# Edge steps of a graph network: the fourth tile's join ahead of the softplus inputs' products, and the dots' add ahead of the second weighing

### Which function is being tuned?

```python
pd0 = p0[edge_dst]
ip1 = jnp.einsum('eum,eum->eu', p1[edge_dst], p1[edge_src]) / 3.0
s0 = jnp.concatenate([pd0, pd0, ip1], axis=-1)
...
w = ssp(edge_attr @ W_f1) @ W_f2 * (ssp(s0 @ W_s1) @ W_s2)      # ssp: softplus - log 2
w1, w2, w3, w4 = jnp.split(w, 4, axis=-1)
x0e, x1e = split_irreps(x[edge_src])
sh0, sh1 = (edge_sh[:, 0], edge_sh[:, 1:4])
out0 = w1 * x0e * sh0[:, None] + w4 * (jnp.einsum('eum,em->eu', x1e, sh1) / jnp.sqrt(3.0))
out1 = w2[:, :, None] * x0e[:, :, None] * sh1[:, None, :] + w3[:, :, None] * x1e * sh0[:, None, None]
edge_feat = merge_irreps(out0, out1)
out = jax.ops.segment_sum(edge_feat, edge_dst, num_segments=old_x.shape[0])
```

### What was edited?

On TensorE, the join of tile 3 is issued together with that of tile 2, before the softplus inputs' products of the next group and no more behind them. On VectorE, the add of the dots of the group before (`add_dots`) is issued before the second weighing of the present group and no more behind it. No instruction is added or dropped.

```diff
                     join(i, c, (0, 1))
                     if not last:
                         turn_drivers(i, c + 1)
-                    join(i, c, (2,))
+                    join(i, c, (2, 3))
                     if not last:
                         hidden_products(i, c + 1)
-                    join(i, c, (3,))
                     if not first:
                         sum_up(i, c - 1, (0, 1))
                     if not last:
...
                         whole_dot(i, c - 1)
                         weigh_dot(i, c - 1)
-                    weigh(i, c, 1, c < 2)
                     if not first:
                         add_dots(i, c - 1)
+                    weigh(i, c, 1, c < 2)
                     if not last:
                         one_driver(i, c + 1, first)
                         soften(i, c + 1)
```

### Where does the old version spend its time?

One profiled execution on the slowest core, in us unless ns is written; L12 is line 12 of the kernel. 1 busy time (PEld: TensorE's weight loads), 2 busy tenths in 40 slices (PEclk: granted clock), 3 DMA queues, 4 the chain that ended last, 5 costly groups with the idle time before them and its releaser, 6 DMA issues. The chain is left out here.

```text
span 3029.8 us, 40106 instructions
## 1 busy us (share of the span) xinstructions
PE 2664.5 (88%) x12633; PEld 1393.2 (46%) x12633; DVE 1748.9 (58%) x2675; ACT 1404.8 (46%) x3277; POOL 1529.0 (50%) x1471
## 2 busy tenths in 40 slices
PE   1699996699999999999999987989998699999956
PEld 1543332344444444444444446733333346778633
DVE  7222234588888888888888874334443623034522
ACT  1112220577777878777777871113332201255310
POOL 4777775676676777667676630346774000000033
PEclk9899998799999999999999997999999799999968
DMA  4411102777777777777777745179896500000445
GB/s 132 134 51 34 34 22 64 241 248 235 253 239 242 247 241 250 236 248 244 239 252 235 243 146 165 32 279 336 319 323 216 141 0 1 1 1 2 139 155 165
DMA packets 195559, 513.99 MB, mean 170 GB/s; under 512 B 49905, under 2 KB 72845, under 8 KB 195453
## 3 DMA queue, kind: packets, MB, share of 16 engines
q0 software_dynamic: 116176, 334.46, 33.8%
q1 hardware_dynamic: 79277, 178.15, 17.2%
HBM read 544.06 MB, written 46.97 MB: 195 GB/s over the span
## 5 line engine op out<-in xcount | busy, mean ns | idle before, releaser
L827 POOL DMA_INDIRECT edge_at_d<-table_d,edge_ids x360 | 468.2, 1301 | 166.3 <-issue 91.8
L835 POOL DMA_INDIRECT edge_at_s<-table_s,edge_ids x360 | 372.5, 1035 | 215.2 <-ACT edge_scaled L1006 119.1
L1006 ACT ACTIVATE edge_scaled<-edge_at_s,edge_rec 128x256 f32<-128x256 f32 x1080 | 449.3, 501 | 0.0
L918 PE MATMUL edge_sums<-edge_msg,edge_spread 128*125 128x512 f32 x720 | 386.1, 618 | 16.2 <-DVE edge_msg L1132 7.6
L688 POOL DMA_INDIRECT records<-records_rec,records_slot x323 | 325.3, 1007 | 108.4 <-issue 95.1
L919 PE MATMUL edge_sums<-edge_scaled,edge_spread 128*125 128x384 f32 x720 | 292.9, 489 | 0.0
L2672 POOL MEMSET switch_none<- 16x128 f32 x1 | 0.2, 195 | 563.2 <-POOLq L1592 563.2
L1100 DVE TENSOR_TENSOR edge_ww<-edge_wb,edge_wa_sb 128x1024 f32<-128x1024 f32 x180 | 219.7, 1220 | 24.8 <-ACT edge_wa_sb L993 16.9
L919 PEld LDWEIGHTS edge_sums<-edge_scaled,edge_spread 128*125 128x125 f32 x720 | 136.2, 189 | 175.5 <-issue 175.5
L1077 DVE TENSOR_TENSOR edge_at_s<-edge_at_s,edge_at_d 128x1536 f32<-128x1536 f32 x90 | 158.4, 1760 | 92.9 <-DMA edge_at_s<-table_s,edge_ids 92.6
L888 PE MATMUL edge_wa<-edge_out_w,edge_hidden 32*128 32x512 f32 x720 | 205.3, 646 | 3.6 <-DVE edge_hidden L1081 3.6
(11 more groups left out here) (422 smaller groups left out, 5135.5 us busy)
## 6 DMA issues: line engine op xcount, KB each, us to landing
experts_mat<-in_L_ffn_w_dram SPq DMA_DIRECT2D x54, 1024.0 KB, 9.0
ffn_mat<-in_L_ffn_w_dram SPq DMA_DIRECT2D x42, 1024.0 KB, 9.0
sw_switch<-in_L_ffn_expert_w_dram SPq DMA_DIRECT2D x16, 1024.0 KB, 9.8
edge_rec<-records SPq DMA_DIRECT2D x90, 80.0 KB
records_rec<-in_edges_dram POOLq DMA_DIRECT2D x9, 660.0 KB, 4.3
edge_at_d<-table_d,edge_ids POOLq DMA_INDIRECT x360
edge_at_s<-table_s,edge_ids POOLq DMA_INDIRECT x360
records<-records_rec,records_slot POOLq DMA_INDIRECT x323
```

What stands on the lines that cost most here:

```text
L827: pool.indirect_dma_start(out=at_d[:, rd, j, :], out_offset=None, in_=table_d, in_offset=bass.IndirectOffsetOnAxis(ap=ids[:, rr, j, 0:1], ...
L835: pool.indirect_dma_start(out=at_s[:, rs, j, :], out_offset=None, in_=table_s, in_offset=bass.IndirectOffsetOnAxis(ap=ids[:, rr, j, 1:2], ...
L918: pe.matmul(sums[0:P, :], spread[:, c % 2, j, :], msg[:, c % 2, j, :], start=(j == 0), stop=False)
L1006: done = act.activation(scaled[:, c % 2, j, m, :, :], units[:, 1 + m:5:3 - m, :], ACT.Copy, scale=rec[:, c % RINGR, j, 33 + m:34 + m])
```

### How fast was the old version?

| | |
|---|---|
| median of 3 runs | 3033.36 us (3031.9 to 3041.3) |
| the profiled execution | 3031.7 us, span 3029.8 us |
| TensorE busy in 900 to 1100 us | 188.05 of 200 us |
| VectorE busy there | 173.65 us |
| ScalarE busy there | 158.91 us |
| GpSimd busy there | 144.23 us |
| share of the DMA engines there | 0.74 |
| granted TensorE clock there | 1.00 |

### What was expected?

No engine was taken as full; a closed loop of three steps through three source-row buffers bound the edge stage. Saving 0.4 us shortens a period by 0.2 us, times 90 is 18 us, giving 3016 us, range 3000 to 3032.

### Did it help?

New time over old: 0.996, so close to no change.

With the change the kernel takes 3018.49 us (median of 12 runs) against 3029.87 us (12 runs) for the kernel before: a ratio of 0.996, 95% interval 0.9945 to 0.9974, so 11.4 us or 0.4% faster. The profiled execution has a span of 3013.6 us against 3029.8 us; one execution of each shows a little more than the medians do. Of these 16.2 us, 14.3 lie in the edge stage: from the first to the last product of source and destination rows it was 540.4 to 1787.6 us before and is 540.2 to 1773.1 us after. Over its 89 distances a step fell from 14.01 to 13.85 us, by 0.16 us.

What follows compares the result with a forecast made beforehand.

Steps and rivals of the forecast that it cites:

- The join fills the hole in front of the products, which start as before: TensorE, edge stage: the fourth tile's join, 0.48 us, runs in the 0.43 us hole; products start at most 0.05 us later.
- VectorE's move is neutral, and the join's move brings the gain: VectorE, edge stage: sum unchanged; the 0.7 us add only moves ahead of a product with slack; the join fills TensorE's hole.
- ScalarE waits 0.55 us a step for the weight products: ScalarE, edge stage: waits about 0.55 us a step (63.2 us over 114 waits), so its last scaling comes about 0.4 us earlier.
- TensorE's work moves up by about 0.4 us: TensorE, edge stage: all its work behind the products comes about 0.4 us earlier.
- Half of it comes off the period, since the loop of three steps holds one period besides fixed parts: Edge-stage loop: 3 periods equal a fixed 27.9 us plus one period, so 0.4 us saved shortens a period by 0.2 us.
- The time from the scaling to the use of the rows that it lets in stays fixed: Source-row loop: scaling ends at 1005.14, the rows it lets in are used at 1016.64, 11.5 us later, counted as fixed.
- its rival: Edge stage: gather latency grows, later second weighing and softplus inputs hold ScalarE 0.15 us a step; 3047 us; chance of slower 0.06.

### Why was the prediction right in time and direction, and where its steps missed?

The forecast was 3016 us, faster; measured were 3018.49 us against 3029.87, ratio 0.996 (0.9945 to 0.9974). The gain was 11.4 us where 18 were forecast. The forecast took them off 3033.36 us, the median of three runs; over 12 runs the kernel before took 3029.87, 3.5 us less. That the forecast time lies only 2.5 us off is in part luck.

The main cause of the gain: TensorE starts the sum over edges 0.59 us sooner behind each turning, because the join of tile 3 fills the 0.43 us in which it stood for the copy of the drivers and the add of the dots is ready when it arrives. The main cause of its small size: TensorE isn't alone in setting the step. Source rows have three buffers, and a new gather waits for the scaling of the group three before; so most of what TensorE saves turns up as longer waits for rows (43.1 us in 800 to 1600 us in place of 19.7, against some 34 us saved in the 57 steps there).

Point by point:

- *The join fills the hole in front of the products, which start as before.* Held: they start 4.45 us behind the turning, 4.46 before, and the wait for the drivers' copy fell from 24.4 to 8.4 us over 57 steps.
- *VectorE's move is neutral, and the join's move brings the gain.* Missed. The joins moved alone left the time at ratio 1.0001 (0.9988 to 1.0013): the sum then stood 0.52 us a step for the add of the dots. The add moved alone gave 0.999 (0.9977 to 1.0004). Only both together gave 0.996. In the old profile the add ended at 1010.61 us and the sum began at 1010.76; whoever takes 0.4 us away in front of the sum has to ask what else it reads, and that row was in the trace.
- *ScalarE waits 0.55 us a step for the weight products.* Misread: 63.2 us over 114 waits is 0.55 us a wait, and a step has two, so 1.11 us a step. No term of the sum hung on it. With the change it is 33.2 us over 57 steps, 0.58 us a step.
- *TensorE's work moves up by about 0.4 us.* The term was too small: it is 0.59 us, since the sum had already lost 0.27 us to the add.
- *Half of it comes off the period, since the loop of three steps holds one period besides fixed parts.* The mechanism was right. The traces give the loop over groups 8 to 87 (mean us; the three stretches add up to three periods):

| kernel | scaling ends, to first issue | issue to product | product to own scaling | period |
|---|---|---|---|---|
| before | 0.99 | 10.83 | 30.23 | 14.01 |
| after | 1.29 | 10.90 | 29.48 | 13.89 |
| joins' move alone | 0.97 | 10.88 | 30.24 | 14.02 |
| add's move alone | 1.16 | 10.90 | 29.80 | 13.94 |
| change, half let in sooner | -0.87 | 11.55 | 28.71 | 13.13 |
| old order, half let in sooner | -2.26 | 12.62 | 30.18 | 13.52 |

  Take one period out of the third stretch: its fixed part is 30.23 - 14.01 = 16.22 us before and 29.48 - 13.89 = 15.59 after, 0.63 less, which agrees with the 0.59 us read on TensorE. Half of that alone would have been 0.31 us a step.
- *The time from the scaling to the use of the rows that it lets in stays fixed.* Missed: it grew from 11.82 to 12.20 us, by 0.38. So (0.63 - 0.38) / 2 = 0.12 us a step came off in this window, 0.16 over the whole stage. Most of the growth (0.30) is GpSimd arriving late at the source gathers. Where it waits for the scaling, the first of them starts 0.81 us after it; it came from its destination gathers without a wait, and mostly later than that, in 51 of these 80 steps, before in 14. Its four destination gathers took 0.4 us more, and the scaling ended sooner; no run separated the two. The forecast had a longer latency in its rival, yet with a cost that would have turned the sign. The saving that was set too small and this growth offset each other, which left 0.16 us a step where 0.2 was forecast.

That the moment at which gathers are let in limits, and not the traffic of the destination rows, was shown by runs. With half of the source gathers let in when two tiles, not four, are scaled, the changed kernel took 2958.98 us (0.9767, 0.9749 to 0.9785) and 13.13 us a step, and TensorE's wait for rows fell from 43.1 to 6.1 us. With destination rows of 128 floats in place of 416 (the rest left out), the DMA share fell from 0.74 to 0.61 and the changed kernel stayed at 3018.18 us (0.9946, 0.9926 to 0.9966) and 13.85 us a step. And with the earlier release the same change was worth more: 13.13 against 13.52 us a step, 0.39 us. The traffic of the source rows is part of the 10.9 us from issue to product; no run varied it.

Why the destination issues take longer, the trace shows as a pattern; no run took the cause away. Timeline of GpSimd and VectorE in the kernel after (lines between are left out at the dots):

```profile
1105.24 1.75 DVE L1110 TENSOR_TENSOR edge_msg<-edge_ww,edge_at_s 128x1536 f32<-128x1536 f32 x1
1105.85 1.96 POOL L827 DMA_INDIRECT edge_at_d<-table_d,edge_ids  x1 [0.30 <-issue]
1107.64 1.76 DVE L1076 TENSOR_TENSOR edge_at_s<-edge_at_s,edge_at_d 128x1536 f32<-128x1536 f32 x1 [0.65 <-DMA edge_at_s<-table_s,edge_ids]
1108.11 2.11 POOL L827 DMA_INDIRECT edge_at_d<-table_d,edge_ids  x1 [0.30 <-issue]
...
1111.51 0.68 DVE L1141 TENSOR_TENSOR k_acc<-k_acc,edge_sums 125x512 f32 x1
1111.77 0.95 POOL L835 DMA_INDIRECT edge_at_s<-table_s,edge_ids  x1 [0.31 <-issue]
```

The first two issues began while VectorE was in a long product with both inputs in SBUF, and both ended 0.82 us after that product did (1106.99 and 1107.81; 1109.40 and 1110.22). The third began during an add that reads one input from PSUM, and took 0.95 us. It is so throughout: from 560 to 1760 us, 148 of the 149 issues that began during one of the two long products ended 0.81 to 0.83 us after it, while the 49 that began with VectorE idle took 0.94 to 0.98 us. Shorter operations with both inputs in SBUF lengthen an issue too: the 64 that began during the product of the dots (L1125, 0.69 us) took 1.01 to 1.46 us. The Trainium skill, page "SBUF — State Buffer", section "SBUF: two separate sides", says that VectorE and GpSimd share a pair of ports that one of them holds for a whole instruction while the other blocks fully, and that a VectorE operation with two SBUF inputs takes it only against a GpSimd operation that reads SBUF. This case's trace agrees: the issue, which reads its row numbers from SBUF, stands until the product is over, and fewer bytes don't shorten it (1.39 us with rows of 128 floats). That the ports are the reason was not tested by a run.

### What carries over to other kernels?

When a piece is moved into an engine's hole, look at what the next piece on that engine reads: if its input is ready only just in time, the hole moves and nothing is won until that producer moves too. Where buffers close a loop over several steps, write the loop as stretches that add up to so many periods; a saving in it comes off divided by the periods that are left, and less whatever the other stretches grow. If such a loop is the limit, releasing a buffer in parts can be worth more than packing the busiest engine: here 60 us on top of the change, or 40 without it, against 11.

### What did the runs show of the hardware that was not expected?

Issues of indirect gathers on GpSimd have a length that depends on VectorE: 0.94 us at the least and up to 2.52 us in the edge stage of the changed kernel, with ends 0.82 us behind the end of VectorE's long product of two inputs in SBUF. An add of VectorE with one input in PSUM left it at 0.94 to 0.95 us (65 issues). Cutting the destination rows from 416 to 128 floats, which took the DMA share from 0.74 to 0.61, left the mean issue at 1.39 us (1.40 with full rows) and the time unchanged.
